# Two graph attentions on one core: q's and k's low halves behind a maximum, z's turning ahead of a projection

## The chip, the cores and the metric

The kernel runs on one core of a Trainium2 chip. Five engines work side by side, each through its own queue in order: TensorE (PE; its weight loads stand as PEld), VectorE (DVE), ScalarE (ACT), GpSimd (POOL) and SyncE (SP), which issues the DMAs. They wait for each other on semaphores. The metric is the device time of one execution in microseconds (us); less is better.

## The reference

Two graph layers run over 64 graphs of 256 nodes with 256 features. The first is an attention with relations, followed by a feed-forward block; the second is an attention with a mask. Cut to what the change touches:

```python
# layer 0
q, k = heads(src @ Wq + bq), heads(src @ Wk + bk)          # 8 heads of 32
attn = softmax(q @ k.T / sqrt(32))
out  = sum((attn * (adj == r)) @ heads(src @ Wv[r] + bv[r]) for r in range(4))
x    = layernorm(src + out @ Wo + bo) * g1 + beta1
x    = layernorm(x + gelu(x @ W1 + b1) @ W2 + b2) * g2 + beta2
# layer 1
e    = leaky_relu(heads(x @ Wq) @ heads(x @ Wk).T, 0.2)
h    = softmax(where(adj > 0, e, -9e15)) @ heads(x @ Wv)
z    = layernorm(h) * g1 + b1
out  = layernorm(concat(z, x) @ Wffn.T) * g2 + b2 + x
```

The adjacency holds 0 and 1 here, so that the kernel's first attention needs two of the four relations; a second, general program in the same kernel is not entered with these inputs.

## The kernel before

One program does three things that follow each other: the first attention (to about 1,200 us), the feed-forward block, and the second attention (from about 1,850 us). Precise products are made of 16-bit halves: a number is split into a high half and a low half, and `three` multiplies high by high, high by low and low by high, so a projection of one batch is twelve matmuls.

Both attentions run one graph (a batch) per step, and a step has 8 slots `h`. The table `AT` gives each stage a slot number; the stage of a batch runs `AT // 8` steps after the batch's first step, in slot `AT % 8`. So several batches are in work at once: in the first attention the stages reach from slot 0 to 54, in the second from 4 to 55. In each slot an engine issues what is due in the order in which the code of its `slot` is written. There is no other scheduler: `AT` and the order of the code set the order on every engine.

**First attention** (`attention_first`), the stages around the change, all in the same step for different batches:

- TensorE: q's projection in slot 7 (`bank_proj<-a_xh,a_wq`), k's in slot 1, the two value projections in slots 3 and 5 (`bank_proj<-a_wn`); score matmuls L1508 in slots 0, 2, 4, 6, transposed scores L1495 in slots 5, 7, 1, 3; the output projection of an older batch in slot 0 (`bank_back<-a_wo`, L1477 to L1479), and in slot 2 the turning of the softmax sums (L1520).
- k's projection waits for q's low half, the first value projection for k's low half (`qk_low`), because all go through the one bank `proj`. The output projection waits for `hl`, the low half of the heads, from GpSimd.
- ScalarE rounds q and k to their high halves (L1221, slots 0 and 2), does the exponentials L1209, spreads the reciprocals (L1263, slot 3) and rounds x (`a_xh`, slot 4).
- VectorE makes the low halves (L1459), the maxima of the scores (L1407, slots 1, 3, 5, 7), the masked products (L1414, the same slots), the residual, the statistics, and the reciprocal of the sums (L1399, slot 3).
- GpSimd makes, from slot 5 on and in this order, x's low half (L1322), a bias, the two halves of the affine step, and `hl` (L1313). It starts when ScalarE has rounded x, and that stands behind the exponential of slot 4.

**Second attention** (`attention_second`): each slot of TensorE begins with three kinds of work for three heads: adding the mask and offset (L2179, L2182), transposed scores (L2193) and scores (L2204). Slot 4 has k's projection behind them, slot 6 the value projection (`bank_proj<-wn`, L2164 to L2166) and the turning of z (L2259), slot 7 the first half of the output projection (`bank_back<-wf`). The turning needs `z1`, the normalised heads, by this chain: VectorE takes the statistics of the heads in slot 4, behind that slot's maximum (L2108); GpSimd makes the root (L1984) and the shift (L1986); ScalarE writes `z1` (L1921, `f_x_sb`) in slot 5. After the turning ScalarE rounds `hh` (L1928), VectorE makes `hl` (L2055), and the output projection reads it. The mask (L2155) is made on VectorE in slot 7, behind `hl`.

Of the kernel before, what the change touches and what calls it, by code (L numbers as in the profile page):

```python
# [6 lines left out]
ALU = mybir.AluOpType  # L7
# [7 lines left out]
P = 128  # L15
B = 64
N = 256
# [915 lines left out]
def attention_first(nc, ctx, x_in, x_out, adj, w, scr, scr_m, shared, wf, other_edges, banks):  # L933
# [7 lines left out]
    RING = 4  # L941
    XS = 4

    AT = {"load": 0, "xh": 4, "xl": 5, "q": 7, "k": 9, "v0": 11, "v1": 13, "q_hi": 8, "k_hi": 10, "q_lo": 8, "k_lo": 10,
          "v0_out": 12, "v1_out": 14, "adj": 10, "store_qk": 11, "edges": 15, "S": 16, "max": 17, "mask": 22,
          "turn_max": 24, "m_hi": 25, "m_lo": 25, "store_m": 26, "ST": 29, "exp": 30, "masked": 31, "values": 34, "res": 36,
          "evac": 41, "turn_sum": 42, "rinv": 43, "spread": 44, "resb": 45, "norm": 46, "hh": 46, "hl": 47, "out": 48, "y": 49,
# [7 lines left out]
    def due(t, h, stage_name):  # L955

        at = AT[stage_name]
        b = back(t, at // H)
        return b if at % H == h and exists(b) else None

    def pair_due(t, h, stage_name):

        for k in range(PAIRS):
            at = AT[stage_name] + 2 * k
            b = back(t, at // H)
            if at % H == h and exists(b):
                return b, k
        return None
# [6 lines left out]
    if True:  # L975
# [378 lines left out]
        def vector(dve):  # L1354
# [21 lines left out]
            def slot(t, h):  # L1376
                if True:
# [23 lines left out]
                    if due_pair := pair_due(t, h, "max"):  # L1401
                        bm, k = due_pair
                        i, c, a0 = bm[1] % 2, k // 2, 2 * (k % 2)
                        dve.wait_ge(scores_done, count(bm, PAIRS, k + 1))
                        if k == 0 and (n := after(back(bm, 2), 1, 1)) is not None:
                            dve.wait_ge(max_turned, n)
                        nc.vector.tensor_reduce(neg_max[:, i, 0:MROWS].rearrange("p (a c t) -> p c a t", a=HQ, c=DC)[:, c, a0:a0 + 2],  # L1407
                                                score[:], AX_X, ALU.max, negate=True).then_inc(max_done, 1)
                    if due_pair := pair_due(t, h, "masked"):
                        be, k = due_pair  # L1410
                        dve.wait_ge(exp_done, count(be, PAIRS, k + 1))
                        if k == 0:
                            dve.wait_ge(mask_ready, count(be, 1, 1))
                        nc.vector.tensor_tensor(linked[:, k], prob[:, k],  # L1414
                                                mask[:, be[1] % 2].unsqueeze(1).to_broadcast([P, 2, NT * N]), ALU.mult).then_inc(link_done, 1)
# [21 lines left out]
                    if bg := due(t, h, "stats"):  # L1437
# [12 lines left out]
                        dve.wait_ge(mv_ready, count(bg, 1, 1))  # L1450
                        nc.vector.tensor_scalar(s["var"][:], mv[:, :, 1], EPS, None, ALU.add).then_inc(seed_chain, 1)
                        nc.vector.tensor_scalar(s["neg_mean"][:], mv[:, :, 0], -1.0, None, ALU.mult).then_inc(seed_chain, 1)
                    for j, name in enumerate(("q", "k")):
                        if bp := due(t, h, name + "_lo"):
                            i = bp[1] % 2
                            dve.wait_ge(qk_high, count(bp, 2, j + 1))
                            for c in range(DC):
                                cols = slice(c * N, (c + 1) * N)
                                last = nc.vector.scalar_tensor_tensor(out=qk[:, i, 2 * j + 1, cols], in0=proj[:, cols],  # L1459
                                                                      scalar=vcol[:, j, c:c + 1], in1=qk[:, i, 2 * j, cols],  # L1460
                                                                      op0=ALU.add, op1=ALU.subtract)
                            last.then_inc(qk_low, 1)
# [156 lines left out]
def attention_second(nc, ctx, x_in, x_out, adj, adj_t, scr, scr_m, ident, late, banks, first_rows, old, finished, before, tag):  # L1619
# [11 lines left out]
    LATE = 3  # L1631

    AT = {"load": 4, "load_adj": 4, "xT": 8, "xh": 8, "xl": 9, "q": 10, "q_hi": 10, "q_lo": 11, "linked": 7, "k": 12, "k_hi": 12, "k_lo": 13,
          "count": 9, "any": 9, "v": 14, "v_out": 14, "zero_q": 12, "far": 10, "store_qk": 13, "mask": 15, "S": 17, "max": 17,
          "offset": 24, "turn_max": 25, "max_rows": 26, "store_m": 26, "ST": 28, "relu": 28, "add": 29, "exp": 29, "halved": 31, "sums0": 37, "sums1": 39, "values": 33, "res": 45,
          "evac": 40, "evac_sums": 39, "turn_sum": 40, "rinv": 41, "turn_heads": 43, "hs": 43, "stats0": 44, "z1": 45, "turn_z": 46, "hh": 46, "hl": 47,
          "out_x": 47, "out": 48, "y": 49, "stats1": 50, "z": 52, "affine": 53, "store": 55}
# [28 lines left out]
    if True:  # L1666
# [494 lines left out]
        def tensor(pe):  # L2161
# [6 lines left out]
            def slot(t, h):  # L2168
                if True:
# [26 lines left out]
                    if one := head_due(t, h, "S"):  # L2196
# [9 lines left out]
                        last.then_inc(scores_done, 1)  # L2206
                    if bx := due(t, h, "xT"):
                        pe.wait_ge(x_loaded[bx[1] % XS], past["x_loaded"] + uses(bx, XS) * 16)
                        if number(bx) == 0:
# [31 lines left out]
                    if bv := due(t, h, "turn_heads"):  # L2241
# [9 lines left out]
                                last = nc.tensor.transpose(back_bank[:, it * D + c * P:it * D + (c + 1) * P],  # L2251
                                                           heads_sb[:, c, it * P:(it + 1) * P], ident[:])
                        last.then_inc(heads_turned, 1)
                    if bg := due(t, h, "turn_z"):
                        pe.wait_ge(hs_ready, count(bg, 1, 1))
                        pe.wait_ge(z1_ready, count(bg, 1, 1))
                        for c in range(DC):
                            for tt in range(NT):
                                last = nc.tensor.transpose(back_bank[:, c * N + tt * P:c * N + (tt + 1) * P], z1[:, tt, c * P:(c + 1) * P], ident[:])  # L2259
                        last.then_inc(z_turned, 1)  # L2260
# [533 lines left out]
```

## Time and profile before

| | us |
|---|---|
| median of 3 runs | 3130.84 |
| lowest, highest run | 3125.04, 3131.06 |
| span of the profiled execution | 3126.7 |
| TensorE busy in it | 3013.9 (96%) |
| VectorE busy | 2484.9 (79%) |
| ScalarE busy | 2006.7 (64%) |
| GpSimd busy | 1672.0 (53%) |

Busy times are for the whole span, from the first to the last instruction of the program; the profile shows no more of its own execution than this span. Matmuls overlap in the record, their ends being modelled, so the time that TensorE really gives to one is the distance to the start of the next. What an engine waited for stands behind its row in square brackets: idle time before it, and what ended that.

### The profile page before, as it was taken

To read this page: it belongs to the slowest core of one execution; us is meant where nothing else is said; L and a number is where in the kernel's file an instruction comes from. 1 tells how busy PE (TensorE), PEld (TensorE's weight loads), DVE (VectorE), ACT (ScalarE), POOL (GpSimd) and SP (SyncE) were. 2 spreads that over 40 slices of the span, in tenths; PEclk is the share of its full clock that TensorE was granted. 3 is DMA by queue.
4 is the path that set the end of the run, shared out by engine and by line. 5 is a ranking of instruction groups with operands and counts; after the bars stand their busy time and mean duration, and the time that the engine had idled before them with its cause. 6 is when DMAs were issued, how large, how long until landed. Compare 5 with 4: busy or idle time off the path is not lost.

```text
span 3126.7 us, 75383 instructions
## 1 busy us (share of the span) xinstructions
PE 3013.9 (96%) x27909; PEld 2052.0 (66%) x27909; DVE 2484.9 (79%) x6763; ACT 2006.7 (64%) x3709; POOL 1672.0 (53%) x1512
## 2 busy tenths in 40 slices
PE   6999999999999989999999999999999999999994
PEld 4666666666666646666666667777777777777773
DVE  6888888888888865666666668888888888888882
ACT  4666666666566665666666647777777777777773
POOL 2555555555555544444444445666666666666664
PEclk9999999999999999999999999999999999999997
DMA  5454444444444432322232234444444444444440
GB/s 176 128 143 147 140 137 135 142 130 141 133 140 133 144 94 78 72 78 78 75 75 78 72 117 135 137 137 144 142 139 142 143 141 141 137 137 137 141 126 30
DMA packets 360385, 382.56 MB, mean 122 GB/s; under 512 B 101312, under 2 KB 268864, under 8 KB 360000
## 3 DMA queue, kind: packets, MB, share of 16 engines
q1 hardware_dynamic: 358848, 376.04, 40.1%
q8 instruction: 226, 3.70, 0.5%
q10 hardware_dynamic: 1152, 1.52, 0.2%
q14 instruction: 159, 1.30, 0.1%
HBM read 242.16 MB, written 118.49 MB: 115 GB/s over the span
## 4 chain that ended last, share of the span: by engine, by line
PE 74%; POOL 8%; DVE 7%; issue 7%; ACT 3%; DMA 1%; SPq 0%; POOLq 0%; DVEq 0%; ACTq 0%
PE bank_down L2300 4%; PE bank_pairs L2179 4%; PE bank_score L1581 4%; PE bank_pairs L2182 3%; PE bank_down L2579 3%; PE bank_down L2580 3%; PE bank_down L2581 3%; PE bank_score L2204 3%; PE bank_pairs L2579 3%; PE bank_pairs L2193 3%; PE bank_pairs L2581 3%; PE bank_pairs L2580 3%; PE bank_proj L2164 3%; PE bank_proj L2166 3%; PE bank_proj L2165 3%
## 5 line engine op out<-in xcount | busy, mean ns | idle before, releaser
L2529 DVE TENSOR_TENSOR f_gl<-f_act,f_gh 128x512 f16<-128x512 f32 x256 | 280.4, 1096 | 238.5 <-ACT f_act L2449 238.3
L1896 ACT ACTIVATE f_gh<-bank_pairs 128x512 f32<-128x512 f32 x512 | 304.0, 594 | 243.1 <-PE bank_pairs L2182 243.0
L2108 DVE CUSTOM_DVE_ANT_0 b_junk<-bank_score,b_mask 128x256 bf16<-128x256 f32 x1024 | 390.2, 418 | 41.9 <-issue 41.3
L1414 DVE TENSOR_TENSOR a_linked<-a_prob,a_mask 128x1024 f32<-128x1024 f32 x256 | 358.3, 1400 | 0.6 <-ACT a_prob L1209 0.6
L2000 POOL TENSOR_TENSOR f_xb<-f_gh 128x512 f32<-128x512 f32 x256 | 335.5, 1310 | 36.1 <-ACT f_gh L1896 35.9
L2444 ACT ACTIVATE f_gh<-bank_pairs,s_f_b 128x512 f16<-128x512 f32 x256 | 175.4, 685 | 246.4 <-PE bank_pairs L2581 246.4
L1984 POOL TENSOR_TENSOR b_nw_root<-b_nw_var,b_minus_halves 128x2 f32<-128x2 f32 x128 | 112.4, 878 | 402.8 <-DVE b_nw_neg_mean L2049 402.8
L1209 ACT ACTIVATE a_prob<-bank_down 128x1024 f32<-128x1024 f32 x256 | 258.9, 1011 | 106.6 <-PE bank_down L1495 100.7
L1407 DVE TENSOR_REDUCE a_neg_max<-bank_pairs 128x4 f32<-128x1024 f32 x256 | 307.2, 1200 | 1.2 <-PE bank_pairs L1508 1.2
L1902 ACT ACTIVATE bank_pairs<-bank_pairs 128x512 f32<-128x512 f32 x512 | 305.7, 597 | 0.0
L2579 PE MATMUL bank_down<-s_w,f_gh 128*128 128x256 f16 x1024 | 279.1, 273 | 2.2 <-ACT a_prob L1209 1.4
L2580 PE MATMUL bank_down<-s_w,f_gh 128*128 128x256 f16 x1024 | 279.1, 273 | 0.0
L2581 PE MATMUL bank_down<-s_w,f_gl 128*128 128x256 f16 x1024 | 279.1, 273 | 0.0
L1459 DVE SCALAR_TENSOR_TENSOR a_qk<-bank_proj,a_vcol,a_qk 128x256 f16<-128x256 f32 x256 | 112.1, 480 | 130.4 <-ACT a_qk L1221 130.4
L2179 PE MATMUL bank_pairs<-b_far,far_ident 128*128 128x512 bf16 x512 | 196.5, 384 | 9.3 <-ACT bank_pairs L1902 8.4
L2579 PE MATMUL bank_pairs<-f_x_parts,s_w 128*128 128x512 f16 x512 | 195.2, 381 | 0.0
L2580 PE MATMUL bank_pairs<-f_x_parts,s_w 128*128 128x512 f16 x512 | 194.9, 381 | 0.0
L2581 PE MATMUL bank_pairs<-f_x_parts,s_w 128*128 128x512 f16 x512 | 194.8, 380 | 0.0
L1322 POOL TENSOR_TENSOR a_xl<-a_x_sb,a_xh 128x512 f16<-128x512 f32 x64 | 74.8, 1169 | 201.7 <-ACT a_xh L1239 195.3
L2486 POOL TENSOR_TENSOR f_z<-f_z,s_f_vrow 128x1024 f32<-128x1024 f32 x32 | 75.9, 2372 | 184.9 <-ACT f_z L2462 184.9
L2449 ACT ACTIVATE f_act<-bank_pairs,s_f_b 128x512 f32<-128x512 f32 x256 | 173.9, 679 | 0.0
L1317 POOL TENSOR_TENSOR a_max_rows<-a_max,a_max_rows 16x128 f16<-16x128 f32 x64 | 27.8, 434 | 251.0 <-ACT a_max_rows L1249 251.0
(279 smaller groups left out, 9398.1 us busy)
## 6 DMA issues: line engine op xcount, KB each, us to landing
qk_scratch<-a_qk SPq DMA_DIRECT2D x128, 256.0 KB, 2.2
qk_scratch<-b_qk SPq DMA_DIRECT2D x128, 256.0 KB, 2.3
a_stack_a<-qk_scratch SPq DMA_DIRECT2D x192, 128.0 KB, 2.9
a_stack_b<-qk_scratch SPq DMA_DIRECT2D x192, 128.0 KB, 2.9
first_rows<-qk_scratch SPq DMA_DIRECT2D x192, 128.0 KB, 2.8
f_gl<-qk_scratch SPq DMA_DIRECT2D x192, 128.0 KB, 2.8
a_x_sb<-x_t SPq DMA_DIRECT2D x64, 256.0 KB, 2.8
a_adj_sb<-adj_t SPq DMA_DIRECT2D x64, 256.0 KB, 2.9
```

The costliest lines, as they stand in the source:

```text
L1209: nc.scalar.activation(prob[:, k].rearrange("p e n -> p (e n)"), score_t[:].rearrange("p e t n -> p (e t n)"), ACT.Exp).then_inc(exp_done, 1)
L1407: nc.vector.tensor_reduce(neg_max[:, i, 0:MROWS].rearrange("p (a c t) -> p c a t", a=HQ, c=DC)[:, c, a0:a0 + 2], score[:], AX_X, ALU.max, ...
L1414: nc.vector.tensor_tensor(linked[:, k], prob[:, k], mask[:, be[1] % 2].unsqueeze(1).to_broadcast([P, 2, NT * N]), ALU.mult).then_inc(link_ ...
L1896: nc.scalar.activation(prob[:, he], score_t[s].rearrange("p t n -> p (t n)"), ACT.Exp, scale=ALPHA).then_inc(exp_done, 1)
L1902: nc.scalar.activation(score_t[s], score_t[s], ACT.Relu, scale=SLOPE - 1.0).then_inc(relu_done, 1)
L2000: nc.gpsimd.tensor_tensor(half_sum[:, 2 * k:2 * k + 2], pair[:, :, 0:N], pair[:, :, N:2 * N], ALU.add).then_inc(half_done, 1)
L2108: last = nc.vector.tensor_tensor_reduce(junk[:, s, it], score[s][:, it], mask[:, i, it], -1.0, 3e38, ALU.add, ALU.min, neg_max[:, i, col:c ...
L2179: nc.tensor.matmul(score_t[s].rearrange("p t n -> p (t n)"), far_ident[:], far[:, r4].rearrange("p t n -> p (t n)"), start=False, stop=Fal ...
L2529: nc.vector.tensor_tensor(gl[:, bu[1] % 2, f], act32[:, f % 2], gh[:, bu[1] % 2, f], ALU.subtract).then_inc(low_done, 1)
L2579: nc.tensor.matmul(out, lhs_h, rhs_h, start=start, stop=False)
L2580: nc.tensor.matmul(out, lhs_h, rhs_l, start=False, stop=False)
L2581: return nc.tensor.matmul(out, lhs_l, rhs_h, start=False, stop=stop)
```

## The change

Three stages move; no instruction is added or removed, and the order on ScalarE, GpSimd and SyncE stays.

```diff
-  "q_lo": 8, "k_lo": 10,          # AT of the first attention
+  "q_lo": 9, "k_lo": 11,
...
+                    for j, name in enumerate(("q", "k")):      # VectorE, behind the maximum, ahead of the masked product
+                        if bp := due(t, h, name + "_lo"):
+                            i = bp[1] % 2
+                            dve.wait_ge(qk_high, count(bp, 2, j + 1))
+                            for c in range(DC):
+                                ...
+                            last.then_inc(qk_low, 1)
...
-                    for j, name in enumerate(("q", "k")):      # VectorE, behind the statistics
-                        if bp := due(t, h, name + "_lo"):
-                            ...
...
-  "mask": 15,                     # AT of the second attention
+  "mask": 14,
...
+                    if bg := due(t, h, "turn_z"):              # TensorE, behind the scores, ahead of the projections
+                        pe.wait_ge(hs_ready, count(bg, 1, 1))
+                        pe.wait_ge(z1_ready, count(bg, 1, 1))
+                        for c in range(DC):
+                            for tt in range(NT):
+                                last = nc.tensor.transpose(...)
+                        last.then_inc(z_turned, 1)
...
-                    if bg := due(t, h, "turn_z"):              # TensorE, behind the projections and the turning of the heads
-                        ...
```

On VectorE in the first attention, from the first maximum of a step to the second masked product, before (L1459 is a low half, twice per batch, `a_neg_max` a maximum, `a_linked` a masked product, `a_rinv` the reciprocal):

```order
L1459 SCALAR_TENSOR_TENSOR a_qk<-bank_proj,a_vcol,a_qk 128x256 x2
L1407 TENSOR_REDUCE a_neg_max<-bank_pairs 128x2x2
L1414 TENSOR_TENSOR a_linked<-a_prob,a_mask 128x1024
L1436 TENSOR_TENSOR a_y<-bank_back,a_resb 128x512
L1441 BN_STATS a_stats<-a_y 128x6 x2
L1446 MEMSET a_touch 128x1
L1448 BN_AGGR a_mv<-a_stats 128x2 x2
L1451 TENSOR_SCALAR a_nw_var<-a_mv 128x2
L1452 TENSOR_SCALAR a_nw_neg_mean<-a_mv 128x2
L1459 SCALAR_TENSOR_TENSOR a_qk<-bank_proj,a_vcol,a_qk 128x256 x2
L1399 RECIPROCAL a_rinv<-bank_back 128x2x4x2
L1407 TENSOR_REDUCE a_neg_max<-bank_pairs 128x2x2
```

The same place in the changed kernel, whose low halves stand in L1415 (other line numbers behind it are 10 higher):

```order
L1407 TENSOR_REDUCE a_neg_max<-bank_pairs 128x2x2
L1415 SCALAR_TENSOR_TENSOR a_qk<-bank_proj,a_vcol,a_qk 128x256 x2
L1424 TENSOR_TENSOR a_linked<-a_prob,a_mask 128x1024
L1446 TENSOR_TENSOR a_y<-bank_back,a_resb 128x512
L1451 BN_STATS a_stats<-a_y 128x6 x2
L1456 MEMSET a_touch 128x1
L1458 BN_AGGR a_mv<-a_stats 128x2 x2
L1461 TENSOR_SCALAR a_nw_var<-a_mv 128x2
L1462 TENSOR_SCALAR a_nw_neg_mean<-a_mv 128x2
L1399 RECIPROCAL a_rinv<-bank_back 128x2x4x2
L1407 TENSOR_REDUCE a_neg_max<-bank_pairs 128x2x2
L1415 SCALAR_TENSOR_TENSOR a_qk<-bank_proj,a_vcol,a_qk 128x256 x2
```

q's low half went behind the first maximum, k's behind the reciprocal and the second maximum.

On TensorE in the second attention, the end of slot 6 and the beginning of slot 7, before (`wn` is the value projection, `s_ident,f_x_sb` the turning of z):

```order
L2164 MATMUL bank_proj<-wn,b_x_early 128x256
L2165 MATMUL bank_proj<-wn,b_x_early 128x256
L2166 MATMUL bank_proj<-wn,b_x_early 128x256
L2259 MATMUL bank_back<-s_ident,f_x_sb 128x128 x4
L2179 MATMUL bank_pairs<-b_far,far_ident 128x512
```

Slot 6 in the changed kernel, from its beginning to the first matmuls of the value projection (the turning is L2212 now):

```order
L2179 MATMUL bank_pairs<-b_far,far_ident 128x512
L2182 MATMUL bank_pairs<-f_gl 128x256 x2
L2193 MATMUL bank_pairs<-f_gl 128x256 x2
L2204 MATMUL bank_score<-first_rows 128x256 x2
L2212 MATMUL bank_back<-s_ident,f_x_sb 128x128 x4
L2164 MATMUL bank_proj<-wn,b_x_early 128x256
L2165 MATMUL bank_proj<-wn,b_x_early 128x256
```

The four transposes went from behind the twelve matmuls of the projection to the place behind the scores.

On VectorE in the second attention, slots 6 and 7 of the changed kernel (`b_junk` is a maximum, `ISA` its reading):

```order
L2108 ISA b_junk,b_neg_max<-bank_score,b_mask 128x256
L2108 ISA b_neg_max 128x1
L2155 TENSOR_SCALAR b_mask<-b_adj_sb 128x512
L2055 TENSOR_TENSOR b_hl<-bank_back,b_hh 128x512
L2105 MEMSET b_touch 128x1
```

Before, the mask stood behind L2149, a slot later; it now stands ahead of `hl`.

## Rows read from the trace of the kernel before

**Rows 1.** Busy time by stretch, second attention: stretch, length, then each engine's busy time
```profile
2400.00:2600.00 200.00, 199.91 (x1907) 146.79 (x1906) 173.04 (x720) 145.12 (x285) 129.84 (x128) 1.00 0.46 142
```

**Rows 2.** Line L1313 from 500 to 1100: durations (ns), first, last; who waited
```profile
L1313 POOL TENSOR_TENSOR a_hl<-a_heads_n,a_hh x35: 2132/2138/2145, 499.0 to 1095.6; 128x512 f16<-128x512 f32 x35
...
  PE bank_back L1477: 11.6, 35
```

**Rows 3.** Timeline, first attention, one batch: start, us, engine, line, operation, [idle before]
```profile
605.57 0.60 PE L1508 MATMUL bank_pairs<-a_stack_b 96*128 96x256 f16 x4
606.50 0.28 PE L1477 MATMUL bank_back<-a_wo,a_hh 128*128 128x256 f16 x1 [0.33 <-POOL a_hl L1313]
...
609.95 0.28 PE L1477 MATMUL bank_proj<-a_xh,a_wk 128*128 128x256 f16 x1
...
611.70 0.38 PE L1520 MATMUL bank_back<-s_ident,a_sums_sb 128*128 128x128 f32 x2
...
613.45 0.61 PE L1495 MATMUL bank_down<-a_stack_a 98*128 98x256 f16 x4
613.89 0.38 PE L1477 MATMUL bank_proj<-a_wn,a_xh 128*128 128x512 f16 x1
...
606.64 0.88 DVE L1459 SCALAR_TENSOR_TENSOR a_qk<-bank_proj,a_vcol,a_qk 128x256 f16<-128x256 f32 x2 [1.22 <-ACT a_qk L1221]
607.43 1.22 DVE L1407 TENSOR_REDUCE a_neg_max<-bank_pairs 128x4 f32<-128x1024 f32 x1
...
612.70 0.88 DVE L1459 SCALAR_TENSOR_TENSOR a_qk<-bank_proj,a_vcol,a_qk 128x256 f16<-128x256 f32 x2 [0.88 <-ACT a_qk L1221]
613.50 0.25 DVE L1399 RECIPROCAL a_rinv<-bank_back 128x16 f32<-128x16 f32 x1
613.66 1.16 DVE L1407 TENSOR_REDUCE a_neg_max<-bank_pairs 128x4 f32<-128x1024 f32 x1
614.74 1.21 DVE L1414 TENSOR_TENSOR a_linked<-a_prob,a_mask 128x1024 f32<-128x1024 f32 x1
...
613.78 0.63 ACT L1263 ACTIVATE a_rinv_wide<-a_rinv 128x512 f32<-128x512 f32 x1 [1.11 <-DVE a_rinv L1399]
614.31 1.00 ACT L1209 ACTIVATE a_prob<-bank_down 128x1024 f32<-128x1024 f32 x1
...
604.30 2.14 POOL L1313 TENSOR_TENSOR a_hl<-a_heads_n,a_hh 128x512 f16<-128x512 f32 x1
```

**Rows 4.** Timeline, second attention, around one turning of z, engine by engine
```profile
2416.92 0.38 PE L2204 MATMUL bank_score<-f_gl 96*128 96x256 f16 x2
...
2421.38 0.27 PE L2164 MATMUL bank_proj<-wn,f_x_parts 128*128 128x256 f16 x1
...
2422.70 0.60 PE L2259 MATMUL bank_back<-s_ident,f_x_sb 128*128 128x128 f32 x4
...
2425.10 0.28 PE L2164 MATMUL bank_back<-wf,f_x_parts 128*128 128x256 f16 x1
...
2441.75 0.60 PE L2259 MATMUL bank_back<-s_ident,f_x_sb 128*128 128x128 f32 x4
...
2417.35 0.42 DVE L2108 CUSTOM_DVE_ANT_0 b_junk<-bank_score,b_mask 128x256 bf16<-128x256 f32 x1 [0.19 <-issue]
...
2423.96 0.69 DVE L2055 TENSOR_TENSOR b_hl<-bank_back,b_hh 128x512 f16<-128x512 f32 x1 [1.60 <-ACT b_hh L1928]
...
2426.22 1.49 DVE L2155 TENSOR_SCALAR b_mask<-b_adj_sb 128x512 bf16<-128x512 int32 x1
...
2419.52 1.08 POOL L1984 TENSOR_TENSOR b_nw_root<-b_nw_var,b_minus_halves 128x2 f32<-128x2 f32 x1 [0.86 <-DVE b_nw_neg_mean L2049]
...
2434.40 0.71 POOL L1984 TENSOR_TENSOR b_nw_root<-b_nw_var,b_minus_halves 128x2 f32<-128x2 f32 x1 [5.40 <-DVE b_nw_neg_mean L2049]
...
2420.91 1.09 ACT L1921 ACTIVATE f_x_sb<-f_y,b_shift,b_nw_root 128x256 f32<-128x256 f32 x2 [0.46 <-POOL b_shift L1986]
```

**Rows 5.** Line L2259, whole span: what its engine waited for ahead of it (us, times)
```profile
  ACT f_x_sb L1921: 7.6, 4
```

More of the change, by code:

```diff
@@ L942, in attention_first @@
     XS = 4
-    AT = {"load": 0, "xh": 4, "xl": 5, "q": 7, "k": 9, "v0": 11, "v1": 13, "q_hi": 8, "k_hi": 10, "q_lo": 8, "k_lo": 10,
+    AT = {"load": 0, "xh": 4, "xl": 5, "q": 7, "k": 9, "v0": 11, "v1": 13, "q_hi": 8, "k_hi": 10, "q_lo": 9, "k_lo": 11,
           "v0_out": 12, "v1_out": 14, "adj": 10, "store_qk": 11, "edges": 15, "S": 16, "max": 17, "mask": 22,
@@ L1408, in slot @@
                                                 score[:], AX_X, ALU.max, negate=True).then_inc(max_done, 1)
+                    for j, name in enumerate(("q", "k")):
[3 more added lines that the diff above has]
+                            for c in range(DC):
+                                cols = slice(c * N, (c + 1) * N)
+                                last = nc.vector.scalar_tensor_tensor(out=qk[:, i, 2 * j + 1, cols], in0=proj[:, cols],
+                                                                      scalar=vcol[:, j, c:c + 1], in1=qk[:, i, 2 * j, cols],
+                                                                      op0=ALU.add, op1=ALU.subtract)
+                            last.then_inc(qk_low, 1)
                     if due_pair := pair_due(t, h, "masked"):
@@ L1452, in slot @@
                         nc.vector.tensor_scalar(s["neg_mean"][:], mv[:, :, 0], -1.0, None, ALU.mult).then_inc(seed_chain, 1)
-                    for j, name in enumerate(("q", "k")):
-                        if bp := due(t, h, name + "_lo"):
[L1455 to L1462, printed above, removed]
                     for tile in range(NT):
@@ L1633, in attention_second @@
     AT = {"load": 4, "load_adj": 4, "xT": 8, "xh": 8, "xl": 9, "q": 10, "q_hi": 10, "q_lo": 11, "linked": 7, "k": 12, "k_hi": 12, "k_lo": 13,
-          "count": 9, "any": 9, "v": 14, "v_out": 14, "zero_q": 12, "far": 10, "store_qk": 13, "mask": 15, "S": 17, "max": 17,
+          "count": 9, "any": 9, "v": 14, "v_out": 14, "zero_q": 12, "far": 10, "store_qk": 13, "mask": 14, "S": 17, "max": 17,
           "offset": 24, "turn_max": 25, "max_rows": 26, "store_m": 26, "ST": 28, "relu": 28, "add": 29, "exp": 29, "halved": 31, "sums0": 37, "sums1": 39, "values": 33, "res": 45,
@@ L2206, in slot @@
                         last.then_inc(scores_done, 1)
+                    if bg := due(t, h, "turn_z"):
[3 more added lines that the diff above has]
+                            for tt in range(NT):
+                                last = nc.tensor.transpose(back_bank[:, c * N + tt * P:c * N + (tt + 1) * P], z1[:, tt, c * P:(c + 1) * P], ident[:])
+                        last.then_inc(z_turned, 1)
                     if bx := due(t, h, "xT"):
@@ L2253, in slot @@
                         last.then_inc(heads_turned, 1)
-                    if bg := due(t, h, "turn_z"):
[L2255 to L2260, printed above, removed]
                     if bf := due(t, h, "out"):
```

## The prediction, made before the changed kernel ran

> **What bounds the kernel now.** I read the busy time by stretch first, then, per stretch, who waits for whom on TensorE, then the timeline of one batch. In a full stretch of the second attention TensorE is busy 199.9 us of 200, VectorE 173.0 [rows 1], so only what delays or relieves TensorE moves the end. Since matmuls overlap in the record, the busy share hides small pauses; for both attentions I therefore take distances between starts. In the first attention there is one pause per batch, always at the same place: the output projection (L1477) waits for GpSimd's low half `hl` (L1313), in 35 batches of 35 [rows 2]. The four score matmuls ahead of it start at 605.57; four of that kind take 0.44 (613.45 to 613.89), so the projection could start at 606.01 and starts at 606.50 [rows 3]: **0.49 us per batch**. The 35 `hl` run from 499.0 to 1095.6, so a batch takes 17.55 us [rows 2]. VectorE's wait of 1.22 for the high half of q, and of 0.88 for that of k [rows 3], which the change fills, has nobody on TensorE waiting behind it. In the second attention TensorE has no pause around the edit: the value projection starts at 2421.38, its twelve matmuls at 0.11 each fill the time to 2422.70, where the turning of z starts, and the next turning is at 2441.75, a batch of 19.05 [rows 4].
>
> **Second attention, the turning of z ahead of the value projection.** The four transposes now come right behind the score matmuls of their slot, so TensorE reaches them at 2421.38 instead of 2422.70. They wait for `z1`, and ScalarE writes `z1` from 2420.91 for 1.09, to 2422.00 [rows 4]. The twelve matmuls that are moved behind it were the cover of that wait; now TensorE stands, and the value projection and everything else stands behind it. How long follows from what sets `z1`. Backwards: ScalarE idled 0.46 for the shift, GpSimd's root idled 0.86 for VectorE's statistics, and VectorE reaches these behind the maximum of the slot, which idled 0.19 and starts at 2417.35, 0.05 after the score matmuls of that slot on TensorE end (2416.92 + 0.38) [rows 4]. So the chain hangs on TensorE itself: from that score start to the end of `z1` it takes 5.08, and TensorE's own work from there to the new place takes 2421.38 - 2416.92 = 4.46. A release reaches TensorE 0.06 after the work that ends (`hl` ends at 606.44, projection at 606.50 [rows 3]). Stall: 5.08 + 0.06 - 4.46 = **0.68 us per batch**. It doesn't heal from batch to batch, since a later TensorE starts the chain later too. The profile has the case already: in the last four batches, where no projection stands ahead, the transposes wait for `z1`, 7.6 us in 4 [rows 5]. Batches with a projection: 64 - 4 = 60. Sum: 60 x 0.68 = **+40.8 us**. Nothing is won against it: `hh` and `hl` come earlier, but the matmuls that use `hl` at 2425.10 begin 0.45 after `hl` ends at 2424.65, so they waited for nothing.
>
> One piece of that chain can shrink. The root took 1.08 here and 0.71 at 2434.40 [rows 4]. If it took 0.71 in the new order, the stall would be 0.31 and the sum 18.6. I keep 1.08: it is followed in VectorE's queue by the same multiplication of q as before, so the same neighbours run beside it. The Trainium skill, "SBUF — State Buffer", section "SBUF: two separate sides", says that a VectorE operation with two SBUF inputs and a GpSimd operation exclude each other for a whole instruction. By that rule the root stands behind that multiplication, and would take its 0.71 only if it started first; the trace shows the long form here and the change leaves their order alone.
>
> **Second attention, the mask ahead of the low half of z.** The mask (L2155, 1.49) goes into the hole in which VectorE waited 1.60 for `hh`, from 2422.36 on [rows 4]. It would end at 2423.85, `hl` would end about 2424.5, and its reader on TensorE comes at 2425.10 + 0.68. Cost 0; a mask 1 us later would still cost 0.
>
> **First attention, the low halves behind the maximum.** Per batch VectorE's work is the same; two places move. *q:* the first maximum (1.22) goes ahead of q's low half. It starts when the score matmuls end, 605.57 + 0.60 + 0.05 = 606.22, so the low half ends near 608.2 instead of 607.52; the k projection, which needs it, starts at 609.95 [rows 3], or 0.49 earlier if the pause ahead of it goes. Cost 0, cover 1.2 us or more. *k:* here the cover is thin. Before, k's low half ended at 613.58 and the value projection, which needs it, started at 613.89 [rows 3]. Now VectorE does the reciprocal (L1399) and the second maximum first, and the reciprocal needs the turned sums of the same slot on TensorE: they start at 611.70 and end 0.38 later, 612.08. From there: release 0.05, reciprocal to maximum 0.16 (613.50 to 613.66), maximum to the next 1.08 (613.66 to 614.74), low half 0.88, release 0.06: 612.08 + 2.23 = 614.31 [rows 3]. VectorE gets to the reciprocal in time: it was free 0.88 ahead of 612.70, at 611.82, and fills holes now. So the value projection stands **0.42 us per batch** (614.31 - 613.89).
>
> Against it goes the 0.49 at the output projection. `hl` ends a chain on GpSimd that begins with the last exponential of the batch, whose scores leave TensorE at 613.45, ahead of the new stall. So TensorE comes to the projection 0.42 later by that clock. And the exponential itself comes earlier: at 614.31 it stood behind the spreading of the reciprocals, which idled 1.11 for the reciprocal; with this 1.37 earlier (612.13 for 613.50) the exponential starts when its scores end, 613.45 + 0.61 + 0.05 = 614.11, 0.20 earlier [rows 3]. 0.42 + 0.20 = 0.62 exceeds 0.49: the old pause goes, with 0.13 to spare. Net: 0.42 - 0.49 = -0.07 per batch. The stages reach over 54 slots, nearly seven steps, so 57 of the 63 steps from batch to batch have the full pattern: **-4 us**. In the first six batches, where nothing covers the projections, a low half behind a maximum of 1.2 may cost up to that twice in two or three of them: 0 to +6, I take +2.
>
> **Sum.** 40.8 - 4 + 2 = +38.8. The profiled span is 3126.7, which gives 3165.5; the median of the runs is 3130.84, 4.1 above that span and inside their own spread of 6.0, so I add to the median: **3169.6 us**, 1.2% slower.
>
> **Rivals.**
> - *`z1` in time (ends on the other side).* If VectorE, freed of the mask in the next slot, reached the statistics of z early enough, `z1` would end by 2421.32 and the stall would vanish; it decides at a gain of 0.68. Left would be the -2 of the first attention: 3128.8. Against: VectorE idles 0.19 ahead of the maximum in front of those statistics, so it is held by TensorE and not by its own work. 8%.
> - *The root without its neighbour:* stall 0.31, 18.6 - 2 = +16.6: 3147.4. 6%.
> - *k's low half in time:* if the reciprocal didn't wait or the maximum were shorter by 0.4, the 0.49 would go with no new stall: 57 x 0.42 = 24 less, 3145.6. Against: the reciprocal, the maximum and the low half are a bare chain behind the turned sums. 12%.
> - *The old pause stays beside the new one:* GpSimd's chain needs to be later only by more than 0.13; every 0.1 beyond that costs 5.7, at most 57 x 0.49 = 28: up to 3197.5. `hl` took 2.13 to 2.15 in all 35 [rows 2], which speaks for a steady chain, but its neighbours on VectorE shift. 12%.
>
> **How the numbers follow.** The forecast has 60%, with its own range 3160 to 3178; the rivals 8, 6, 12 and 12; 2 are left for the unseen. The range 3143 to 3193 takes in the forecast, the second and third rival and half of the fourth, and leaves out the first. 0.2% is about what a measurement of this kernel can tell from no change: faster than that needs the first and third rival together, 3%; within it is the first alone, 7%; slower 90%.
>
> **What would show it.** In the changed profile: the transposes of z wait for `z1` in all 64 batches, some 0.5 to 0.7 each, and a batch of the second attention takes 19.05 + 0.68 = 19.7; the pause at the output projection (L1477 for `hl`) is gone or below 0.1; the value projection of the first attention waits for k's low half, about 0.4 each; VectorE waits at the reciprocal for the turned sums; a batch there takes 17.4 to 17.6. Wrong would be a second attention still at 19.05, or a first one off by more than 0.2 per batch.

## The result, and the profile after

The changed kernel takes 3180.16 us, median of 4 runs (3175.95 to 3182.51), beside 3128.26 for the kernel before: ratio **1.0163, 95% interval 1.0149 to 1.0178**. By the ratio that is 51 us slower; the forecast was 1.24% and 38.8 us. The profiled span went from 3126.7 to 3176.7. Its 50.0 us, taken from the starts of the same instructions in both traces (`hl` in the first attention, `hh` in the second): up to the first `hl`, the start of the first attention's pipe, +9.4, its batches up to batch 59 -4.8, from there to the second attention's batch 0 -1.8, the 59 steps from batch 0 to batch 59 of the second attention +46.4, the end +0.8. Two things were as forecast in kind, a stall at the turning of z and a small gain in the steady first attention; the third, the start, cost nearly five times the +2 of the sum.

**Second attention.** Busy time by stretch of the changed kernel (columns as in [rows 1]):

```profile
500.00:700.00 200.00, 197.45 (x2099) 125.40 (x2098) 184.89 (x272) 123.20 (x230) 111.48 (x105) 1.00 0.46 140
2400.00:2600.00 200.00, 190.97 (x1801) 140.59 (x1829) 163.99 (x699) 140.15 (x274) 123.76 (x123) 1.00 0.44 135
```

TensorE, which [rows 1] show at 199.91 of 200, is busy 190.97 in the second line. Who waited for whom in the same stretch (us, times, longest), and then all waits ahead of the turning of z, line L2212 now, over the whole span (us, times):

```profile
PEld bank_back L2212 <- issue: 8.1, 10, 0.9
PE bank_back L2212 <- ACT f_x_sb L1921: 5.6, 10, 0.6
```

```profile
  ACT f_x_sb L1921: 44.1, 64
```

[Rows 5] had 7.6 in 4, the batches at the end where no projection stands ahead. Now all 64 wait for `z1` (`f_x_sb`). The 0.6 each is less than what is lost, because the record lets the matmuls ahead run on into the pause; the distances tell it. The timeline around one turning, the rows that answer to [rows 4]:

```profile
2421.71 0.38 PE L2204 MATMUL bank_score<-first_rows 96*128 96x256 f16 x2
2422.13 0.42 DVE L2108 CUSTOM_DVE_ANT_0 b_junk<-bank_score,b_mask 128x256 bf16<-128x256 f32 x1 [0.19 <-issue]
2424.31 1.08 POOL L1984 TENSOR_TENSOR b_nw_root<-b_nw_var,b_minus_halves 128x2 f32<-128x2 f32 x1 [0.85 <-DVE b_nw_neg_mean L2049]
2425.70 1.09 ACT L1921 ACTIVATE f_x_sb<-f_y,b_shift,b_nw_root 128x256 f32<-128x256 f32 x2 [0.47 <-POOL b_shift L1986]
...
2425.95 0.38 PE L2204 MATMUL bank_score<-first_rows 96*128 96x256 f16 x2
2426.93 0.63 PE L2212 MATMUL bank_back<-s_ident,f_x_sb 128*128 128x128 f32 x4 [0.60 <-ACT f_x_sb L1921]
...
2427.07 1.32 DVE L2155 TENSOR_SCALAR b_mask<-b_adj_sb 128x512 bf16<-128x512 int32 x1
2427.40 0.27 PE L2164 MATMUL bank_proj<-wn,f_x_parts 128*128 128x256 f16 x1
...
2428.31 0.68 DVE L2055 TENSOR_TENSOR b_hl<-bank_back,b_hh 128x512 f16<-128x512 f32 x1
```

From the scores at 2421.71 to the end of `z1` (2425.70 + 1.09 = 2426.79) it takes 5.08, to the hundredth what it took before, with the root at 1.08 and the same small pauses. The transposes start 0.14 after `z1` ends; the projection starts 0.47 after them. The low half of z (L2055) follows the mask without a wait: its pause of 1.60 in [rows 4] is gone, and no one gains from that. From one turning to the next it is 19.85 us in nearly all steps, against 19.05 to 19.06.

**First attention, steady.** The rows that answer to [rows 3], one batch of the changed kernel:

```profile
613.72 0.27 PE L1477 MATMUL bank_back<-a_wo,a_hh 128*128 128x256 f16 x1
...
618.91 0.38 PE L1520 MATMUL bank_back<-s_ident,a_sums_sb 128*128 128x128 f32 x2
...
620.66 0.61 PE L1495 MATMUL bank_down<-a_stack_a 98*128 98x256 f16 x4
621.50 0.39 PE L1477 MATMUL bank_proj<-a_wn,a_xh 128*128 128x512 f16 x1 [0.23 <-DVE a_qk L1415]
...
611.50 2.16 DVE L1424 TENSOR_TENSOR a_linked<-a_prob,a_mask 128x1024 f32<-128x1024 f32 x1
...
619.33 0.26 DVE L1399 RECIPROCAL a_rinv<-bank_back 128x16 f32<-128x16 f32 x1 [0.22 <-PE bank_back L1520]
619.51 1.16 DVE L1407 TENSOR_REDUCE a_neg_max<-bank_pairs 128x4 f32<-128x1024 f32 x1
620.58 0.86 DVE L1415 SCALAR_TENSOR_TENSOR a_qk<-bank_proj,a_vcol,a_qk 128x256 f16<-128x256 f32 x2
...
611.42 1.16 POOL L1313 TENSOR_TENSOR a_hl<-a_heads_n,a_hh 128x512 f16<-128x512 f32 x1
```

The output projection at 613.72 has no pause left. The value projection could start 0.44 after the four score matmuls of 620.66, at 621.10, and starts at 621.50: a new stall of 0.40 for k's low half, against 0.49 that went. The reciprocal now waits for the turned sums. Line L1313 from 500 to 1100, as in [rows 2]:

```profile
L1313 POOL TENSOR_TENSOR a_hl<-a_heads_n,a_hh x35: 1152/1159/1166, 506.8 to 1099.9; 128x512 f16<-128x512 f32 x35
```

(1099.9 - 506.8) / 34 = 17.44 us per batch, 0.10 less than the 17.55 of [rows 2]. The row shows one more thing: `hl` takes 1.16 where it took 2.14. Why comes below.

**First attention, start.** VectorE's rows of batch 0 and TensorE's k projection, of the kernel before and of the changed one:

```profile
11.83 0.88 DVE L1459 SCALAR_TENSOR_TENSOR a_qk<-bank_proj,a_vcol,a_qk 128x256 f16<-128x256 f32 x2 [2.19 <-ACT a_qk L1221]
14.60 0.43 DVE L1382 TENSOR_TENSOR a_bias_n<-a_bias_n 128x256 f32<-128x256 f32 x1 [1.29 <-DMA s_f_b<-ffn_b]
...
12.85 0.37 PE L1477 MATMUL bank_proj<-a_xh,a_wk 128*128 128x256 f16 x1 [2.06 <-DVE a_qk L1459]
```

```profile
14.49 0.42 DVE L1382 TENSOR_TENSOR a_bias_n<-a_bias_n 128x256 f32<-128x256 f32 x1 [3.98 <-DMA s_f_b<-ffn_b]
14.83 1.22 DVE L1384 TENSOR_TENSOR a_wn<-a_stage,a_wn 128x1024 f16<-128x1024 f32 x1
15.97 0.87 DVE L1415 SCALAR_TENSOR_TENSOR a_qk<-bank_proj,a_vcol,a_qk 128x256 f16<-128x256 f32 x2
...
16.98 0.37 PE L1477 MATMUL bank_proj<-a_xh,a_wk 128*128 128x256 f16 x1 [6.29 <-DVE a_qk L1415]
```

Batch 0's low half of q stood ahead of the preparation of the value weights (L1382, L1384). Now it stands behind it, and that preparation waits for a load until 14.49: TensorE waits 6.29 where it waited 2.06. In the batches after it the maximum is in front. TensorE's waits for low halves in the first 90 us (us, times, longest), before and after:

```profile
PE bank_proj L1477 <- DVE a_qk L1459: 8.2, 6, 2.1
```

```profile
PE bank_proj L1477 <- DVE a_qk L1415: 18.4, 8, 6.3
```

10.2 us more. The granted clock also falls in this stretch of the changed kernel, to 0.71 from 10 to 20 us, a mean between its two levels (2.4 and 1.2 GHz), behind the pause of 6.29 on TensorE; it was 1.00 before:

```profile
10.00:20.00 10.00, 3.41 (x16) 1.75 (x13) 2.86 (x5) 2.56 (x5) 4.90 (x2) 0.71 0.42 114
```

The first half of batch 0's value projection shows the price: 3.51 from its start to the next half's (21.63 to 25.14), 2.24 before (17.50 to 19.74), so 1.3 of the loss at this place alone. Busy time up to the first output projection, which starts at 80.18 before and at 90.25 now, before and after:

```profile
0.00:80.18 80.18, 56.14 (x478) 34.50 (x479) 50.47 (x73) 35.26 (x67) 20.65 (x22) 1.00 0.59 176
```

```profile
0.00:90.25 90.25, 61.31 (x477) 35.98 (x478) 50.40 (x73) 35.00 (x67) 20.40 (x22) 0.89 0.54 156
```

TensorE takes 5.2 longer for the same matmuls. Against that, waits for the stacks' loads that it had in the first 90 us before, 5.1 together, are gone:

```profile
PE bank_pairs L1508 <- DMA a_stack_b<-qk_scratch: 2.3, 1, 2.3
PE bank_down L1495 <- DMA a_stack_a<-max_scratch: 1.9, 1, 1.9
PE bank_pairs L1508 <- DMA a_stack_a<-qk_scratch: 0.9, 1, 0.9
```

So the 10.1 by which that projection is later are about 10.2 of waits for low halves, less 5.1 for loads, and 5.2 of slower matmuls.

### The profile page after: what moved, and what is told of

Same layout as the page of the kernel before. It is cut to its first block, busy times and chain, and to the rows that moved or that the text cites. A ratio compares the mean times of both kernels' runs of the same rounds, so it can differ in the third digit from the quotient of the medians.

```text
span 3176.7 us, 75194 instructions
## 1 busy us (share of the span) xinstructions
PE 3007.2 (95%) x27720; PEld 2050.0 (65%) x27909; DVE 2515.3 (79%) x6763; ACT 2016.1 (63%) x3709; POOL 1676.6 (53%) x1512
## 4 chain that ended last, share of the span: by engine, by line
PE 67%; DVE 18%; issue 8%; ACT 3%; POOL 3%; DMA 1%; DVEq 0%; SPq 0%; POOLq 0%; ACTq 0%
PE bank_score L1581 6%; PE bank_proj L1477 4%; PE bank_down L2579 3%; PE bank_down L2580 3%; PE bank_down L2581 3%; PE bank_proj L1479 3%; PE bank_proj L1478 3%; PE bank_pairs L2579 3%; PE bank_pairs L2581 3%; PE bank_pairs L2580 3%; DVE b_junk L2108 3%; PE bank_pairs L1508 3%; DVE b_stats L2038 3%; PE bank_down L1495 3%; PE bank_score L1578 2%
## 5 line engine op out<-in xcount | busy, mean ns | idle before, releaser
L1424 DVE TENSOR_TENSOR a_linked<-a_prob,a_mask 128x1024 f32<-128x1024 f32 x256 | 399.1, 1559 | 0.6 <-ACT a_prob L1209 0.6
L2000 POOL TENSOR_TENSOR f_xb<-f_gh 128x512 f32<-128x512 f32 x256 | 335.4, 1310 | 77.6 <-ACT f_gh L1896 77.4
L1578 PE MATMUL bank_score<-a_prob,a_pick 128*32 128x256 f32 x2048 | 158.9, 382 | 0.0
L1346 POOL TENSOR_TENSOR a_z<-a_z,a_vrow 128x512 f32<-128x512 f32 x64 | 138.8, 2169 | 14.2 <-ACT a_z L1277 14.2
```

The lines of the kernel that those rows point to most:

```text
L1424: nc.vector.tensor_tensor(linked[:, k], prob[:, k], mask[:, be[1] % 2].unsqueeze(1).to_broadcast([P, 2, NT * N]), ALU.mult).then_inc(link_ ...
L1578: last = nc.tensor.matmul(sums_t[part, 0:N], pick[:, c], prob[:, pair, e, cols], start=k == 0, stop=k == 3)
L2000: nc.gpsimd.tensor_tensor(half_sum[:, 2 * k:2 * k + 2], pair[:, :, 0:N], pair[:, :, N:2 * N], ALU.add).then_inc(half_done, 1)
```

## The experiments

| kernel | ratio to before | 95% interval |
|---|---|---|
| low halves of q and k only (`e1_first`) | 1.0014 | 1.0004 to 1.0024 |
| turning of z and mask only (`e2_second`) | 1.0134 | 1.0117 to 1.0151 |
| mask only (`e3_mask`) | 0.9990 | 0.9980 to 1.0000 |
| turning amid the projection, and mask (`e4_half`) | 1.0024 | 1.0014 to 1.0035 |
| low halves, batch 0 in the old place (`e5_first_b0`) | 1.0003 | 0.9993 to 1.0012 |
| low halves, batches 0 to 5 in the old place (`e6_first_b6`) | 0.9986 | 0.9976 to 0.9996 |
| k's low half only (`e7_k`) | 1.0021 | 1.0012 to 1.0031 |
| q's low half only (`e8_q`) | 1.0022 | 1.0011 to 1.0034 |
| turning and mask, zeroing of q later (`e9_zero`) | 1.0130 | 1.0114 to 1.0146 |
| kernel before, rounding of x earlier (`e10_xh`) | 0.9986 | 0.9977 to 0.9995 |
| q's low half from batch 6 on, rounding earlier (`e11_q_xh`) | 0.9987 | 0.9978 to 0.9996 |
| both low halves from batch 6 on, rounding earlier (`e12_b6_xh`) | 0.9985 | 0.9976 to 0.9994 |

A hundredth of a per cent is 0.31 us. Line numbers are each kernel's own. The edits are shown against the kernel before, cut to the numbers and lines that move; `...` and the comments stand for the rest.

**The parts alone.** First the two halves of the change.

```diff
-  "q_lo": 8, "k_lo": 10,
+  "q_lo": 9, "k_lo": 11,                    # and VectorE's block behind the maximum, as in the change
```

> Only the low halves of q and k go behind the maximum; the second attention is as before. Theory: a batch of the first attention takes 17.45 (17.55 before), 57 batches win 5.7, and the filling of the pipeline loses 11, so the whole is +5 (about 3133 to 3134). Rival (the late start in the changed kernel's profile was an accident of that execution): only the gain of the steady batches shows, -5 to -6 (about 3123).

Measured: +0.14%, some 4 us. The batch went to 17.45, so the steady part wins its 5; the start loses more than that (TensorE waits 18.0 for low halves in the first 90 us, as in the whole change).

```diff
-  "mask": 15,
+  "mask": 14,                               # and turn_z ahead of the projections, as in the change
```

> Only the turning of z and the mask move. Theory: the turning waits for z1 in every batch that has a value projection, a batch takes 19.85 (19.05 before), 60 x 0.80 = 48, less 2 to 3 that were gained between the feed-forward block and the first turning: +44 to +48 (about 3173 to 3176). Rival (part of the loss of the second attention comes from the first's later end): +35 to +41, a batch near 19.7.

Measured: +1.34%, 42 us (37 to 47 by the interval), and 19.84 from turning to turning; the 59 steps cost 46.2 in its trace. The whole loss of the second attention is in these two edits. The mask alone tells which:

```diff
-  "mask": 15,
+  "mask": 14,
```

> Only the mask moves, ahead of the low half of z. Theory: it fills a hole of VectorE that nobody waits for: 0 (within 3), a batch stays at 19.05. Rival (the mask makes hl late, and hl the output projection): 0.1 to 0.3 per batch, +6 to +18.

Measured: 0.9990, no loss, the batch still 19.06. So the mask costs nothing, and the 0.79 per batch belong to the turning.

**Is it the cover?** Here the turning stands between the two halves of the value projection, so six of the twelve matmuls are back in front of it.

```diff
                         for tile in range(NT):
+                            if tile == 1 and (bg := due(t, h, "turn_z")):
+                                turn_z(bg)
                             nodes = slice(tile * P, (tile + 1) * P)
```

> The mask moves, and the turning of z stands in the middle of the value projection, behind six of its twelve matmuls. Theory (the price is the missing cover of z1): six matmuls give 0.65 of cover back, so the wait falls from 0.77 to 0.12, a batch takes 19.15 to 19.2, +6 to +9. Rival (the price is the change of work on TensorE between scores, transposes and projection, wherever the transposes stand ahead of a projection matmul): the loss stays near 0.8 per batch, +45.

Measured: +0.24%, 7.5 us, and 19.19 per batch. The turning and the rounding that writes `z1`:

```profile
2421.56 1.09 ACT L1921 ACTIVATE f_x_sb<-f_y,b_shift,b_nw_root 128x256 f32<-128x256 f32 x2 [0.46 <-POOL b_shift L1986]
...
2422.80 0.63 PE L2212 MATMUL bank_back<-s_ident,f_x_sb 128*128 128x128 f32 x4
```

`z1` ends at 2422.65, and the transposes start 0.15 later with no wait that the record shows. Six matmuls at 0.11 give back 0.66 of the 0.79; what is left, 0.13 per batch, is what was measured. The stall is as long as the cover that is missing: that is shown.

**What lengthens the chain to `z1`.** The root took 1.08 beside VectorE's zeroing of q; here the zeroing goes a slot later.

```diff
-  "zero_q": 12, ... "mask": 15,
+  "zero_q": 13, ... "mask": 14,             # and turn_z ahead of the projections, as in the change
```

> The second part of the change alone, and VectorE's zeroing of q for the next graph (0.6 us of it) one slot later, so that it doesn't lie beside GpSimd's square root any more. In the kernel with the second part alone the square root takes 1.08 us and stands in the chain from S to z1 that TensorE waits for. Theory that the two engines keep each other from SBUF: the square root takes 0.71 again as where it stands alone, the chain shortens by about 0.37, the second attention's period goes from 19.85 to about 19.48, and the kernel takes about 22 us less than the second part alone (near 3150 where the kernel before takes 3128). Rival: the square root's 1.08 comes from something else, or the zeroing then makes the stack's loads late: period 19.8 or more, no gain.

Measured: 1.0130 where `e2_second` has 1.0134, a gain of some 1 us that the intervals don't tell from none. Yet the root takes 0.71 in all 128 cases, and where nothing else happens the batch is 19.48. Busy time by stretch, one batch each:

```profile
2025.94:2045.42 19.48, 19.25 (x183) 13.97 (x182) 16.95 (x70) 13.91 (x29) 12.33 (x13) 1.00 0.45 137
2064.90:2085.30 20.40, 19.42 (x183) 13.83 (x182) 16.98 (x70) 13.90 (x29) 12.32 (x13) 1.00 0.45 131
```

What TensorE waited for ahead of the score matmuls (L2204) over the whole span, weight loads and matmuls counted each (us, times):

```profile
  DMA first_rows<-qk_scratch: 21.9, 26
  DMA f_gl<-qk_scratch: 15.6, 24
```

Theory and rival were each half right. The neighbour makes the root long, and without it the batch is 0.37 shorter; but zeroing later makes the stacks' transfers late (50 such waits, 4 in `e2_second`), and 34 of the 59 steps are longer than 19.52. The mean step was 19.71. The 8.5 that the steps gain on `e2_second` are nearly all lost outside them: the first turning comes 5.9 later (1907.59 for 1901.70), and the end behind the 60th is 1.6 longer. The zeroing itself also got longer, in its new place behind another operation of GpSimd:

```profile
2417.93 1.46 DVE L2142 TENSOR_TENSOR b_qk<-b_qk,b_any_link 128x1024 f16<-128x1024 f16 x1
2417.58 1.26 POOL L2000 TENSOR_TENSOR f_xb<-f_gh 128x512 f32<-128x512 f32 x1
```

It took 0.68 in the kernel before (2419.35) and takes about 1.5 in 60 of 64 batches here: what the root no longer loses comes back at the zeroing. How much of its lateness comes from this and how much from the later slot was not separated.

**The start.** Batch 0, then batches 0 to 5, keep the low halves in the old place.

```diff
+  if (bp := due(t, h, name + "_lo")) and number(bp) >= 1:          # new place; e6_first_b6: >= 6
+      ...
+  if (bp := low_early(t, h, name + "_lo")) and number(bp) < 1:     # old place and slot; e6_first_b6: < 6
```

> The first attention's part of the change alone, but batch 0 keeps its low halves in their old place. Theory: in the changed kernel batch 0's low half of q stands on VectorE behind the preparation of the value weights, which waits for a DMA; that cost 4.1, and a lower granted clock behind it some 1.3 more. Without it the gain of the steady batches is nearly bare: -1 to +1 against before (about 3127), 4 to 6 below the first part alone. Rival (the loss at the start is that of low halves behind maxima in batches 1 to 5): as the first part alone, +4 to +5.

> As the one before, but batches 0 to 5 keep their low halves in the old place. Theory: the whole loss at the start (11) goes, the steady gain of 0.10 per batch stays: -4 to -6 (about 3121 to 3123). Rival (the steady gain is given back when the first attention ends): 0.

Measured: 1.0003 and 0.9986, against 1.0014 with every batch moved. So batch 0 cost about 3 us and batches 1 to 5 some 5 more; without them the steady gain stands alone, 4 us. The intervals of neighbours in this row overlap, so each step is rough, but TensorE's waits for low halves in the first 90 us fall by as much: 18.0 with every batch moved, 14.6 with batch 0 in the old place, and in the last one:

```profile
PE bank_proj L1493 <- DVE a_qk L1475: 9.1, 6, 2.4
```

9.1, near the 8.2 of before. The slower matmuls stayed: this kernel was granted 0.63 from 20 to 40 us, TensorE's own time up to the first output projection is 60.7, and it won all the same, that projection starting at 81.98 (93.92 with every batch moved). Of the 11.9 us between these two, 9 are waits for low halves. And as the clock fell here behind waits for low halves of at most 2.4, the pause of 6.29 is not shown to be what lowers it in the changed kernel.

**Which of the two low halves.**

```diff
-  "q_lo": 8, "k_lo": 10,
+  "q_lo": 8, "k_lo": 11,                    # with k's block alone behind the maximum; e8_q: "q_lo": 9, "k_lo": 10, and q's
```

> In the first attention only k's low half goes behind the second maximum, q's stays. Theory: this half alone makes both the new wait of the value projection (0.4) and the end of the wait for hl (0.49), so a steady batch takes 17.45 to 17.5; the start loses less, since q's low half isn't moved: 0 to +3. Rival (the wait for hl goes because VectorE no longer waits for q): a steady batch takes 17.55 + 0.4 = 17.9 or more, +20.

> In the first attention only q's low half goes behind the first maximum, k's stays. Theory: nobody on TensorE waits for q's low half, the wait for hl stays: a steady batch takes 17.55 as before; the start loses 5 to 8: +5 to +8. Rival (the wait for hl goes because VectorE no longer waits for q): a steady batch takes 17.06 to 17.1, -20.

Measured: 1.0021 and 1.0022. With q alone that is the loss that was expected. With k alone I had expected most of the gain, and it didn't come: 17.57 per batch from 500 to 1100. Waits of that kernel from 500 to 700:

```profile
DVE a_qk L1469 <- ACT a_qk L1221: 8.9, 11, 0.8
PEld bank_proj L1487 <- DVE a_qk L1415: 6.8, 11, 0.6
PE bank_proj L1487 <- DVE a_qk L1415: 3.7, 11, 0.3
```

The pause at the output projection is gone, but VectorE still waits 0.8 for a high half in each batch and comes to the reciprocal late by its own work: the turned sums, which start at 618.71, end 0.38 later, so it could start by 619.14, and it starts at 619.25. Behind it k's low half is 0.11 later, the value projection stands 0.51 instead of 0.40 (620.46 + 0.44 to 621.41), and that is the difference between 17.57 and 17.45. Some of the first twenty batches take 18.1 to 18.2, which I did not follow up. With q alone the old pause stays, the batch is 17.56, and the first `hl` of the pipe starts at 86.9, as late as in the whole change (86.8; 77.4 before). Neither half wins alone: k's move takes the pause out of TensorE's queue, q's takes a wait out of VectorE's. Line L1313 of the two, k alone and then q alone:

```profile
L1313 POOL TENSOR_TENSOR a_hl<-a_heads_n,a_hh x34: 1151/1158/1162, 505.8 to 1085.7; 128x512 f16<-128x512 f32 x34
```

```profile
L1313 POOL TENSOR_TENSOR a_hl<-a_heads_n,a_hh x34: 2132/2137/2145, 509.1 to 1088.6; 128x512 f16<-128x512 f32 x34
```

`hl` is short where the pause is gone, and long where it stays.

**Can the pause be taken out without the change?** The kernel before with one number moved.

```diff
-  "xh": 4,
+  "xh": 3,
```

> The kernel before with one number changed: in the first attention ScalarE rounds x to its high half one slot earlier. Nothing of the changed kernel's edits is in it. Theory: the pause at the output projection that the kernel before has (0.49 us in each batch, for GpSimd's high half of the heads) comes from the chain that begins with ScalarE's rounding of x, ahead of which other work of ScalarE waits; with the rounding earlier the pause goes and no new wait takes its place, the period goes from 17.55 to about 17.06 and the kernel is 25 to 28 us faster (about 3100). Rival: GpSimd's queue is full in the slots ahead or the earlier rounding delays ScalarE's exponential, so that the pause stays or moves: within 5 us of the kernel before, or slower.

(`hl` is the low half of the heads; the text above calls it the high half.) Measured: 0.9986, 4 us, not 28. The pause is gone, and `hl` takes 1.16 there too. But who waits from 500 to 700 now is this, and the masked product's rows of the kernel before and of this one (busy us, mean ns) tell why:

```profile
PEld bank_score L1581 <- DVE a_linked L1414: 7.9, 11, 0.7
PE bank_score L1581 <- DVE a_linked L1414: 4.8, 11, 0.5
```

```profile
L1414 DVE TENSOR_TENSOR a_linked<-a_prob,a_mask 128x1024 f32<-128x1024 f32 x46 | 63.5, 1381 | 0.0
```

```profile
L1414 DVE TENSOR_TENSOR a_linked<-a_prob,a_mask 128x1024 f32<-128x1024 f32 x45 | 72.8, 1619 | 0.0
```

That is 0.24 longer on the mean of the four masked products of a batch, and nearly all of it is in one of them, which took 1.21 at 614.74 before. It now starts behind another operation of GpSimd, not behind `hl`:

```profile
613.69 2.07 DVE L1414 TENSOR_TENSOR a_linked<-a_prob,a_mask 128x1024 f32<-128x1024 f32 x1
613.41 1.27 POOL L1334 TENSOR_TENSOR a_resb<-a_res,a_vrow 128x512 f32<-128x512 f32 x1
```

What GpSimd no longer loses, VectorE loses. Some batches at the start of the pipe run at 17.1 to 17.2, as expected, and then it settles at 17.54. Two more kernels tried to win on both sides:

```diff
-  "xh": 4, ... "q_lo": 8, "k_lo": 10,
+  "xh": 3, ... "q_lo": 9, "k_lo": 10,       # q in the new place from batch 6 on
+  "xh": 3, ... "q_lo": 9, "k_lo": 11,       # e12_b6_xh: both in the new place from batch 6 on
```

> Only q's low half behind the maximum (from batch 6 on, so that the start stays as it was), k's low half in its old place, and ScalarE's rounding of x one slot earlier; nothing of the second part. Theory that VectorE's own queue became the bound when the rounding alone was moved (there TensorE waited 0.5 in each batch for VectorE's masked product instead of 0.3 to 0.6 for the high half of the heads): q's move takes a wait of some 0.4 out of VectorE's queue, so that the masked product is in time, and with k's low half early the value projection doesn't wait either: period 17.55 to 17.1 to 17.3, 15 to 25 us faster than the kernel before (3103 to 3113). Rival: GpSimd's and VectorE's operations lie beside each other wherever they are moved, the time won comes back as longer masked products, and the period stays at 17.45 to 17.55 (3120 to 3128).

> Both low halves behind the maximum from batch 6 on, and ScalarE's rounding of x one slot earlier; nothing of the second part. Without the earlier rounding this form has a period of 17.45 and takes 3123. Theory that the value projection's wait for k's low half sets the period there: the earlier rounding changes nothing that TensorE waits for, period 17.43 to 17.47, 3120 to 3125. Rival that VectorE is what runs out: GpSimd's work falls elsewhere beside VectorE's, masked products get longer or shorter, and the period moves by over 0.1 either way.

Measured: 0.9987 and 0.9985, 17.48 and 17.45 per batch. In the first TensorE waits for the masked product again (4.0 in 11 from 500 to 700); that is its rival's case. In the second it waits 2.5 in 11 for k's low half, as in the whole change, which the theory had expected. Four kernels (`e6_first_b6`, `e10_xh` and these two) are 0.13 to 0.15% faster than the kernel before, and nothing here tells one of them from another.

## Why the prediction was right, and where not

- **The stall at the turning of z: right, a seventh too small.** The chain from the scores to `z1` was 5.08 as reckoned, TensorE's own work ahead of the new place unchanged, the stall the same in every step, and the half cover gave half of it back. Two small terms were mis-sized. "A release reaches TensorE 0.06 after" was read from GpSimd's low half ahead of an f16 matmul; from ScalarE to these f32 transposes it is 0.14. And what follows the transposes now starts 0.47 after them, 0.43 before. 19.85 - 19.05 is 0.80 where 0.68 was forecast; over the 59 steps that is 46.4 measured, where 59 x 0.68 is 40. The rows for the release were at hand: in the kernel before, in the last batches, `z1` ends at 3050.19 and the transposes start at 3050.33. I took the nearer stage's row instead of the nearer instruction's.
- **The root and its neighbour: kept at 1.08, and it was.** Moving the neighbour made it 0.71 in all cases (`e9_zero`). So the reason given was the right one, and the rival was a real mechanism that this change doesn't set off.
- **The mask: 0, and 0.** Shown alone.
- **Steady first attention: -0.07 forecast, -0.10 measured.** The new stall was 0.42 in the working and 0.40 in the trace, by the chain that was named: turned sums, reciprocal, maximum, low half. The old pause went, and GpSimd's chain came earlier by what was forecast (0.20): from the scores of L1495 to the start of `hl` it is 8.21 now (603.21 to 611.42) and was 8.40 (613.45 to 621.85). But it went not with "0.13 to spare". `hl` ends at 612.58 and the output projection starts at 613.72, 1.14 to spare. The step reckoned with `hl` at 2.14. It was long because it started at 604.30, 0.19 behind a masked product of VectorE that began at 604.11 and took 1.32. In the changed kernel `hl` starts at 611.42, 0.08 ahead of the masked product of 611.50; `hl` takes 1.16, and the product 2.16. So a shift of some tenths turned round which of the two stands back, and 0.98 went from GpSimd's side to VectorE's, which here had room for it. With k alone (`e7_k`) `hl` starts 0.18 to 0.50 ahead, and the product takes 2.06 to 1.73: in both kernels it ends 2.23 to 2.25 after `hl` starts, wherever it began. The Trainium skill, "SBUF — State Buffer", section "SBUF: two separate sides", has it that of a VectorE operation with two SBUF inputs and a GpSimd operation the one that starts first holds the shared port for the whole instruction. The trace agrees, with 2.14 and 1.16 for `hl`, 1.32 and 2.16 for the product. The fourth rival, the old pause staying, lost its ground with this, since a chain that is 0.98 shorter has that much more room.
- **The start: +2 forecast, about +9 measured.** This is the step that failed: "a low half behind a maximum of 1.2 may cost up to that twice in two or three of them: 0 to +6, I take +2". Batch 0 doesn't stand behind a maximum. It stands behind the preparation of the value weights, which waits for a load until 14.49, and TensorE waits 4.2 longer there alone; the sum had no term for that. Batches 1 to 3 wait 2.10, 1.99 and 1.63 ahead of the k projection (0.38, 1.01 and none before) and 2.10, 2.10 and 0.13 ahead of the first value projection (1.41, 1.40 and none): 5.9 more in three batches, the upper end of the 0 to +6, where +2 was taken. The 5.1 of loads that vanish and the 5.2 of slower matmuls were not in the working either; that they all but cancel is luck. The new place in the queue had to be read for batch 0, where other work stands, not only for the pattern.

Together: second attention +46 for +41, start +9 for +2, steady -5 for -4, so 50 for 39. The measured 3180.16 lies inside the range of 3143 to 3193, which is 50 wide, and above the 3160 to 3178 of the forecast itself.

## What to carry to other kernels

A step that waits for another engine has the work queued ahead of it as its cover: before it is moved up, follow its input's chain back to where it leaves the same engine, and compare that length with the work that will be left between. Read the new place for the first passes of a pipe as well, where preparations and loads stand in the same queue. And where two engines hold each other up, reckon both: a pause removed on one may come back as a longer operation on the other.

## What was not expected of the hardware

Which of two neighbours stands back is decided by a tenth of a microsecond and is then worth a whole one: `hl` on GpSimd took 1.16 or 2.14 and never anything between from 500 to 1100, in the two kernels of the case by whether it started 0.08 ahead of VectorE's masked product or 0.19 behind it. Taking GpSimd's loss away with one number lengthened one of four masked products from 1.21 to 2.07 and left the period at 17.54; putting the root's neighbour a slot later lengthened that neighbour from 0.68 to 1.46. And the granted clock of a row need not show how fast the matmuls in it were: `e1_first` has 1.00 from 20 to 40 us, yet its first half of a value projection took 3.50 there (21.64 to 25.14), as in the changed kernel, whose row has 0.78 from 20 to 30.
